# Expert results laid out by combining step and partition, routed rows loaded in neighbour pairs

### Which function is being tuned?

```python
x = x + gnn(layernorm(x), adj)             # attention over the 64 nodes of a graph
def ffn(x):                                 # x: [8192 tokens, 128]
    shared = gelu(x @ W1s + b1s) @ W2s + b2s
    rw = softmax(x @ Wr)                    # Wr: [128, 8]
    topw, topi = top_k(rw, 2)
    topw = topw / sum(topw)
    mask = sum(one_hot(topi, 8) * topw[..., None], -2)
    h = gelu(einsum('bsd,edf->bsef', x, W1p) + b1p)   # W1p: [8, 128, 512]
    priv = einsum('bsef,efd->bsed', h, W2p) + b2p
    return shared + einsum('bsed,bse->bsd', priv, mask)
x = x + ffn(layernorm(x))
```

### What does the change do?

The rows of `results_dram` are ordered by combining step, partition, tile of the step and choice, instead of by choice and token; the places that travel with the rows follow this order. A partition's 16 rows of a step, 8 tokens with two results each, then lie in one piece of 8 KB, and one load brings them, where there were two loads with pieces of 512 bytes. The adds read every second row of the buffer. In `load_tile`, a partition takes two neighbouring rows (1,040 bytes in one piece) instead of rows 128 apart.

```diff
-    results_v = results_dram[0:TOP * TOKENS, :].rearrange("(k t p) d -> p k t d", p=P, k=TOP)
+    results_v = results_dram[0:TOP * TOKENS, :].rearrange("(m p t k) d -> p m t k d", p=P, t=CT, k=TOP)
...
-        yb = w_f[:, 0:2 * TOP * CT * D].rearrange("p (c k t d) -> p c k t d", c=2, k=TOP, t=CT)
+        yb = w_f[:, 0:2 * TOP * CT * D].rearrange("p (c t k d) -> p c t k d", c=2, k=TOP, t=CT)
...
-                sp.dma_start(xt[:, c, :, :], rows_dram[bass.ds(row, RB), :].rearrange("(h p) w -> p h w", p=P)).then_inc(s_xt[c], 16)
+                sp.dma_start(xt[:, c, :, :], rows_dram[bass.ds(row, RB), :].rearrange("(p h) w -> p h w", p=P)).then_inc(s_xt[c], 16)
...
-                    hold(sp, s_yb[c], 32 * k)
-                for j in range(TOP):
-                    sp.dma_start(yb[:, c, j, :, :], results_v[:, j, bass.ds(CT * m, CT), :]).then_inc(s_yb[c], 16)
+                    hold(sp, s_yb[c], 16 * k)
+                sp.dma_start(yb[:, c, :, :, :], results_v[:, bass.ds(m, 1), :, :, :].rearrange("p a t k d -> p (a t) k d")).then_inc(s_yb[c], 16)
...
-                V.tensor_scalar(ids, ids, float(2 * GROUP), None, ALU.add)
+                V.tensor_scalar(ids, ids, float(TOP * CT * P), None, ALU.add)
...
-                dve.wait_ge(s_yb[c], 32 * (k + 1))
+                dve.wait_ge(s_yb[c], 16 * (k + 1))
...
-                V.tensor_tensor(a, a, yb[:, c, 0, :, :], ALU.add).then_inc(s_add0, 1)
+                V.tensor_tensor(a, a, yb[:, c, :, 0, :], ALU.add).then_inc(s_add0, 1)
...
-                V.tensor_tensor(a, a, yb[:, c, 1, :, :], ALU.add).then_inc(s_add, 1)
+                V.tensor_tensor(a, a, yb[:, c, :, 1, :], ALU.add).then_inc(s_add, 1)
...
-    t, k = np.meshgrid(np.arange(-2 * TPG, 0), np.arange(TOP), indexing="ij")
-    places[:, K_PLACE:K_PLACE + 2 * TPG * TOP] = p[:, None] + (t * P + k * TOKENS).reshape(1, -1)
+    t, k = np.meshgrid(np.arange(CT), np.arange(TOP), indexing="ij")
+    places[:, K_PLACE:K_PLACE + 2 * TPG * TOP] = p[:, None] * CT * TOP + (t * TOP + k - CT * TOP * P).reshape(1, -1)
```

### What did one profiled run look like?

How to read it: one execution, slowest core, us unless ns; L and a number is a source line. 1 busy time by engine, 2 the same in 40 slices (tenths; PEclk the granted TensorE clock), 3 DMA queues, 4 the chain that set the end, 5 groups by cost and what they waited for, 6 DMA issues and landing times.

```text
span 619.1 us, 17774 instructions
## 1 busy us (share of the span) xinstructions
PE 486.8 (79%) x4413; PEld 365.8 (59%) x4414; DVE 462.7 (75%) x1649; ACT 447.3 (72%) x960; POOL 322.8 (52%) x336
## 2 busy tenths in 40 slices
PE   1476666677665663599879999999999999997993
PEld 0354444555454542267657777777777777784773
DVE  6378888888878875496557777777777777774896
ACT  2375566665556664568579899999999999997881
POOL 4023677777776777683005555555555555555000
PEclk9779677777777775699999999999999999999998
DMA  6511222222222511102113232323222322221998
GB/s 174 162 27 37 76 62 65 68 64 68 69 83 82 149 45 47 36 31 69 35 36 86 69 85 68 85 68 85 68 83 71 84 70 81 73 64 50 273 296 235
DMA packets 76013, 53.92 MB, mean 87 GB/s; under 512 B 15554, under 2 KB 69067, under 8 KB 75988
## 3 DMA queue, kind: packets, MB, share of 16 engines
q1 hardware_dynamic: 67012, 34.57, 21.8%
q0 software_dynamic: 8976, 19.04, 8.8%
HBM read 29.30 MB, written 24.28 MB: 87 GB/s over the span
## 4 chain that ended last, share of the span: by engine, by line
PE 43%; POOL 21%; issue 14%; DVE 9%; DMA 6%; ACT 4%; SPq 2%; DVEq 0%; POOLq 0%; ACTq 0%
POOL expert_rows L457 16%; PE bank L1239 6%; PE bank L1217 5%; PE bank L1241 5%; PE bank L1240 5%; PE bank L1219 5%; PE bank L1218 5%; PE bank L1228 5%; POOL rstd L469 4%; PE bank L1207 3%; DMA w_f<-w 3%; DMA w_f<-expert_results 2%; DVE is_rel L938 1%; DVE acc L1039 1%; POOL var_eps L467 1%
## 5 line engine op out<-in xcount | busy, mean ns | idle before, releaser
L497 POOL DMA_INDIRECT expert_results<-xn,yid x144 | 142.0, 986 | 142.0 <-DVE xn L1026 119.1
L457 POOL DMA_INDIRECT expert_rows<-rowbuf,pos x128 | 134.9, 1054 | 59.7 <-issue 36.2
L619 ACT ACTIVATE axT<-bank,bias_t 128x256 f32<-128x256 f32 x288 | 119.4, 465 | 18.8 <-PE bank L1219 12.8
L1076 PE MATMUL bank<-axT,xnT 128*64 128x128 f32 (+1 forms) x768 | 61.8, 318 | 25.4 <-ACT axT L533 25.4
L1217 PE MATMUL bank<-xth,w_h 128*128 128x256 f16 x288 | 78.6, 273 | 1.2 <-DVE xtl L1015 0.9
L1219 PE MATMUL bank<-xth,w_l 128*128 128x256 f16 x288 | 78.5, 273 | 0.0
L1218 PE MATMUL bank<-xtl,w_h 128*128 128x256 f16 x288 | 78.5, 273 | 0.0
L519 ACT ACTIVATE rowbuf<-acc,shift,rstd 128x256 f32 (+1 forms) x64 | 33.2, 590 | 56.9 <-DVE shift L798 37.3
L1001 DVE SCALAR_TENSOR_TENSOR is_rel<-axT,is_rel 128x512 f16<-128x512 f32 x72 | 50.0, 694 | 32.2 <-ACT is_rel L627 32.2
L1076 PEld LDWEIGHTS bank<-axT,xnT 128*64 128x64 f32 x768 | 49.3, 172 | 39.0 <-issue 19.5
L1001 DVE SCALAR_TENSOR_TENSOR hid_parts<-axT,hid_parts 128x512 f16<-128x512 f32 x72 | 49.9, 692 | 27.1 <-ACT hid_parts L627 27.1
(11 more groups left out here) (180 smaller groups left out, 1385.7 us busy)
## 6 DMA issues: line engine op xcount, KB each, us to landing
xt<-expert_rows SPq DMA_DIRECT2D x72, 130.0 KB, 2.3
w_f<-expert_results SPq DMA_DIRECT2D x16, 512.0 KB, 5.5
acc<-x SPq DMA_DIRECT2D x16, 256.0 KB, 3.0
out<-acc SPq DMA_DIRECT2D x8, 512.0 KB, 3.9
w_f<-w SPq DMA_DIRECT2D x1, 2304.0 KB, 16.4
expert_results<-xn,yid POOLq DMA_INDIRECT x144
adj_sb<-adj SPq DMA_DIRECT2D x16, 128.0 KB, 2.3
expert_rows<-rowbuf,pos POOLq DMA_INDIRECT x128, 2.3
```

Source lines behind the costliest of these rows:

```text
L457: nc.gpsimd.indirect_dma_start(out=rows_dram[:, :], out_offset=bass.IndirectOffsetOnAxis(ap=pos[:, c, t, j:j + 1], axis=0), in_=rowbuf[:, ...
L497: nc.gpsimd.indirect_dma_start(out=results_dram[:, :], out_offset=bass.IndirectOffsetOnAxis(ap=yid[:, c, h:h + 1], axis=0), in_=yt[:, c, h ...
L619: last = nc.scalar.activation(hid[:, f, RB * c:RB * (c + 1)], bank[:, 2 * c + f // 2, RB * (f % 2):RB * (f % 2 + 1)], ACT.Gelu, bias=bias_ ...
L1076: MM(out_ps, xnT[:, c, n * NODES:(n + 1) * NODES], axT[:, rels[0]:rels[-1] + 1, n * NODES:(n + 1) * NODES], start=(n < 2), stop=False, ski ...
```

### What were the times without the change?

| | before |
|---|---|
| time, median of three runs | 621.66 us |
| span of the profiled execution | 619.1 us |
| TensorE busy | 486.8 us (79%) |
| VectorE busy | 462.7 us (75%) |
| ScalarE busy | 447.3 us (72%) |
| GpSimd busy | 322.8 us (52%) |
| DMA packets, data | 76,013, 53.92 MB |
| tile loads `xt<-expert_rows` | 72 of 130.0 KB, 2.3 us to landing |
| result loads `w_f<-expert_results` | 16 of 512.0 KB, 5.5 us to landing |
| output stores `out<-acc` | 8 of 512.0 KB, 3.9 us to landing |

### Faster or slower?

New time over old: 0.9981, so close to no change.

The changed kernel took 619.85 us (median of 16 runs, 618.95 to 620.91), the kernel before 621.12 us beside it (16 runs, 620.45 to 622.2). The ratio is 0.9981, 95% interval 0.9973 to 0.9988: faster by 0.19%, about 1.2 us.

The account below looks back on a forecast made before the run. Everything was to be decided in the tail, with TensorE, VectorE and the DMA engines full and VectorE waiting for result loads only twice. Gains of 1.36 + 0.2 = 1.6 us took 621.66 to 620.0 us, range 618.2 to 621.8.

Parts of the forecast that it names:

- The routed stretch: From 290 to 560 us: shorter tile loads, issued ahead, where nobody waits for them; 0 us counted.
- The first wait of 0.77 us: VectorE's wait for result loads before the first combining step: goes away, only a quarter counted, 0.2 us.
- The last wait of 1.36 us: VectorE's wait before the last combining step: rows land 1 to 2 us earlier and fill it, 1.36 us gained.
- The rival, 8 KB pieces moving a fifth slower: Tail: DMA engines move 8 KB pieces slower, transfers set the pace, eight steps lose about 0.4 us each: 624.5 us.
- The sum: Whole kernel: 1.36 + 0.2 = 1.6 us gained, from 621.66 to 620.0 us.
- faster by over 0.2%: Outcome class for the whole kernel's time, given chance 0.56; within 0.2% got 0.33, slower by over 0.2% 0.11.

### Why was the prediction right, and where a step of it missed?

**The main cause.** The kernel's end hangs on the rows of the last combining step. Count the tail from VectorE's first shared-expert instruction after the routed tiles. VectorE gets TensorE's last product 43.89 us into it with or without the change; VectorE then waits for those rows, 1.36 us before and 0.76 us after. The rows come sooner because a step's rows now come by one load of 8 KB pieces: in each of the last four steps they are complete 5.8 to 6.1 us after the issue, where the two loads with 512-byte pieces needed 6.7 to 6.8 us from the first issue. Two things went together in that. A piece of 8 KB moves at 26.5 GB/s on a DMA engine (309 ns, the median), a piece of 512 bytes at 19.0 GB/s (27 ns); and the second issue, which began 0.57 us after the first, is gone. With the new layout alone, the tile loads as before, the kernel took 0.9983 of the time before, with the full change 0.9981. The long pieces are needed: with one load forced to write short pieces the kernel was slower than before (1.0014). What the spared issue adds is open. With two loads of 4 KB pieces the kernel took 0.9982, as if only the pieces counted, but in its trace those rows took 6.4 to 6.6 us and the last wait was 1.06 us, as if the second issue cost most of the gain.

**The routed stretch: 0 us.** Right. The stretch from the first tile load to the last scatter of results takes 269.5 us before and 566.6 - 296.7 = 269.9 us after, though a tile load lands in 2.2 us instead of 2.3. With neighbouring rows in the tile loads alone the kernel took 0.9992 of the time (0.9983 to 1.0001): no gain shown, a small one not excluded.

**The first wait of 0.77 us: a quarter of it counted, 0.2 us.** The mechanism was right and the rest too generous. The wait went away, and nothing of it reached the end: the new layout alone had a lead of 0.85 us at the first step and none at the last product. VectorE looks full before the change because it makes up its delay, at 5.3 us a step, while TensorE's pace is 5.5 us. For the same reason a new wait of 0.77 us in the third step cost nothing. This has a limit, some 0.2 us a step: where waits came late or added up, TensorE's last product came later, 44.47 us into the tail with the neighbouring rows alone (waits of 0.73, 0.31 and 0.40 us) and 45.00 us with short pieces (1.29 and 0.77 us).

**The last wait of 1.36 us: all of it counted.** This is the step that missed, in size. The prediction had the rows land 1 to 2 us earlier, enough to fill the wait. They landed 0.6 us earlier in the profiled execution (0.8 us with the new layout alone). It had counted the length of the issues that would be spared, 1.76 us for two against 0.4 to 0.9 us for one, as if it came off the landing; but the second of those issues began only 0.57 us after the first, and the rest of its length passed while the DMA engines were already moving data (at a share of 1.1 to 1.2). The wait that was left is real time: with the last load issued ahead of its store it vanished, and the kernel took 0.9965 of the time before.

**The rival, 8 KB pieces moving a fifth slower.** The prediction's other way had the DMA engines slower with such pieces, so that the transfers would set the pace of every step, and named 624.5 us; its own eight steps at 0.4 us each would give 624.9. The pieces moved 1.4 times as fast by the median packet, 1.3 times by the mean; the DMA share fell from 1.04 to 0.85 at about the same rate of bytes.

**The sum.** 1.6 us forecast, 1.2 us measured, 620.0 against 619.85 us. That the two times lie so close is partly luck: the forecast took off 0.4 us too much, from a time that was 0.5 us too high (621.66 us, the median of three runs; beside the changed kernel the kernel before took 621.12 us). The forecast named "faster by over 0.2%" as likeliest, and the ratio of 0.9981 lies just inside 0.2%. The two profiled executions show only 0.6 us of it in the tail; two traces of the old loads and two of the new ones differ by 1.1 us there on average. The 0.6 us ahead of the tail is no part of the change that could be shown: in five kernels that do the same work up to the tile loads, the first of these was issued at 296.7, 297.7, 298.8, 299.0 and 299.5 us.

### What carries over to other kernels?

An engine that shows no idle time may still not set the end: look at the last instruction for which it waits on another engine, and at whether its steps are shorter than the other's. A wait in the middle of such a stretch is then free as far as the steps behind it can make it up, and only the one after the slower engine's last product is sure to be worth its length. When several small loads are merged, check that the pieces get long on both sides, and count issue time only as far as the last issue begins later.

### What did the runs show of the hardware?

- A load whose pieces are 8 KB in DRAM but 512 bytes in the buffer (pitch 520 bytes) is recorded in packets of 8 KB that take 446 ns, against 309 ns with 8 KB on both sides. That is close to 16 packets of 512 bytes at 27 ns, 432 ns: here the finer side set the time.
- Swapping the order of a 512 KB store and a 1 MB load in every step raised the landing of the load from 6.0 to 8.2 us and that of the store from 3.8 to 8.3 us, at 263 instead of 281 GB/s.
- In the third step of the changed kernel one straggler held up the load: the last 8 KB packets of the load of that step came one after another, some 0.3 us apart, until 586.0 us, when most of the 128 had ended by 583.8 us; a packet of 16 KB that took 1.40 us began ahead of that load's own packets, at 578.66 us. That the two belong to the same engine is likely, but the records don't name engines.
- The first 1 MB load of the tail, with no other load ahead of it, landed 4.8 us after its issue, the shortest of all eight. The Trainium skill, page "DMA: Bandwidth & Descriptors", section "Anatomy of one DMA — SWDGE (gpsimd) path", gives some 2.0 us plus the bytes at 436 GB/s for a load issued from GpSimd, by which 1 MB would be an estimated 4.4 us; these are issued from the sync engine, and the trace's 4.8 us is close to it.
